# Score and maximum matmuls in 64-row tiles, two heads side by side in two banks

## The edit

A score or maximum matmul contracts only the rows of its own head, within 64 rows, and the even and the odd head's matmuls follow each other into two banks. k_t loses its copies and their zeros. Scores have two pairs of banks instead of three banks, the ring three banks instead of four. One exponential covers both banks of a pair. The causal mask of the maxima, one matmul of 128 rows, becomes two per head of 64 rows. The chunks of maxima of a step are issued as pairs, at two points of it instead of up to four. The prologue's list of maxima is changed to pairs likewise.

```diff
-SCORE_BANKS, RING_BANKS = 3, 4
+SCORE_PAIRS, RING_BANKS = 2, 3
 
 
 def step_parts(e):
 
-
-    w = step_width(e)
-    if w > BANK // 2:
-        return [(p, p + 1, s, s + 1) for s in range(2) for p in range(2)]
-    if w > BANK // 4:
-        return [(0, 2, s, s + 1) for s in range(2)]
-    return [(0, 2, 0, 2)] if e < NSTEP - 1 else [(p, p + 1, 0, 2) for p in range(2)]
+    return [(0, 1), (1, 2)] if step_width(e) > BANK // 2 else [(0, 2)]
...
-                many = min(HG, BANK // w)
-                many = many if many != 3 else 2
-                chunks += [([(h, qt, k0, w) for h in range(h0, h0 + many)], slot) for h0 in range(0, HG, many)]
+                many = 2 if w <= BANK // 2 else 1
+                for slab in range(0, 2, many):
+                    chunks += [([(2 * s + parity, qt, k0, w) for s in range(slab, slab + many)], slot) for parity in range(2)]
...
-CHUNKS_OF = [3, 4, 3, 2, 5, 4, 2, 2, 1, 5, 4, 3]
-assert sum(CHUNKS_OF) == NCHUNK and len(CHUNKS_OF) == NSTEP
-
-
-def chunks_of_step(e):
-    return range(sum(CHUNKS_OF[:e]), sum(CHUNKS_OF[:e + 1]))
+PAIRS_OF = [2, 2, 2, 1, 2, 2, 1, 1, 1, 2, 2, 2]
...
-        select = sb("select", [P, P], BF16)
+        select = sb("select", [P, 2, P], BF16)
...
-        k_t = sb("k_t", [P, 2, 2, 2, L], F32R)
+        k_t = sb("k_t", [P, 2, 2, L], F32R)
...
-        scores = ps("scores", [P, SCORE_BANKS, BANK])
+        scores = ps("scores", [P, SCORE_PAIRS, 2, BANK])
...
-            def take(where, use, i, *read, banks=RING_BANKS):
-
-                at = min(range(banks), key=lambda b: freed[b])
+            def take(where, use, i, *read, banks=RING_BANKS, beside=None):
+
+                at = min((b for b in range(banks) if b != beside), key=lambda b: freed[b])
...
-            def max_chunk(n, g, m, where, banks=RING_BANKS):
-
-                segments, _ = CHUNKS[m]
-                if m == 0:
+            def max_pair(n, g, j, where, banks=RING_BANKS):
+
+                if 2 * j == 0:
                     pe.wait_ge(stack_stored, STACK_ROUNDS * n + STACK_ROUNDS // 2)
-                if m == NCHUNK0:
+                if 2 * j == NCHUNK0:
                     pe.wait_ge(stack_stored, STACK_ROUNDS * (n + 1))
-                to = take(where, "max", m, (max_reduced, NCHUNK * n + m + 1), banks=banks)
-                todo = []
-                for i, (h, qt, k0, w) in enumerate(segments):
-                    todo.append((to[:, i * w:(i + 1) * w], q_t[:, g % 2, h // 2, qt * P:(qt + 1) * P],
-                                 k_t[:, g % 2, h // 2, h % 2, k0:k0 + w]))
-                if k0 + w == (qt + 1) * P:
-                    many = len(segments)
-                    ends = to[:, 0:many * w].rearrange("p (s k) -> p s k", k=w)[:, :, w - P:w]
-                    todo.append((ends, select[:], causal[:].unsqueeze(1).broadcast_to([P, many, P])))
-                for t, (out, a, k) in enumerate(todo):
-                    last = nc.tensor.matmul(out, a, k, start=t == 0, stop=t == len(todo) - 1,
-                                            skip_group_check=True)
-                last.then_inc(max_scores, 1)
+                to = [take(where, "max", 2 * j, (max_reduced, NCHUNK * n + 2 * j + 1), banks=banks)]
+                to += [take(where, "max", 2 * j + 1, (max_reduced, NCHUNK * n + 2 * j + 2), banks=banks,
+                            beside=bank_of[where, "max", 2 * j])]
+                _, qt, k0, w = CHUNKS[2 * j][0][0]
+                many = len(CHUNKS[2 * j][0])
+                diagonal = k0 + w == (qt + 1) * P
+                for i in range(many):
+                    for parity in range(2):
+                        rows = slice(ROWS * parity, ROWS * parity + ROWS_QK)
+                        slab = CHUNKS[2 * j + parity][0][i][0] // 2
+                        last = nc.tensor.matmul(to[parity][:, i * w:(i + 1) * w], q_t[rows, g % 2, slab, qt * P:(qt + 1) * P],
+                                                k_t[rows, g % 2, slab, k0:k0 + w], start=i == 0,
+                                                stop=i == many - 1 and not diagonal, skip_group_check=True)
+                        if i == many - 1 and not diagonal:
+                            last.then_inc(max_scores, 1)
+                if diagonal:
+                    for half, wide in ((0, P), (1, P // 2)):
+                        for parity in range(2):
+                            rows = slice(ROWS * parity, ROWS * (parity + 1))
+                            ends = to[parity][:, 0:many * w].rearrange("p (s k) -> p s k", k=w)[:, :, w - wide:w]
+                            last = nc.tensor.matmul(ends, select[rows, half, :],
+                                                    causal[rows, 0:wide].unsqueeze(1).broadcast_to([ROWS, many, wide]),
+                                                    start=False, stop=half == 1, skip_group_check=True)
+                            if half == 1:
+                                last.then_inc(max_scores, 1)
...
-                for i, (p0, p1, s0, s1) in list(enumerate(step_parts(e)))[first:end]:
+                for i, (s0, s1) in list(enumerate(step_parts(e)))[first:end]:
                     a = PART0[e] + i
                     pe.wait_ge(exp_done, NPART * n + a + 1)
-                    for c, (parity, slab) in enumerate((p, s) for p in range(p0, p1) for s in range(s0, s1)):
-                        last = nc.tensor.matmul(scores[:, a % SCORE_BANKS, c * w:(c + 1) * w],
-                                                k_t[:, g % 2, slab, parity, kt * P:(kt + 1) * P],
-                                                q_t[:, g % 2, slab, q0:q0 + w], start=True, stop=True,
-                                                skip_group_check=True)
+                    for c, slab in enumerate(range(s0, s1)):
+                        for parity in range(2):
+                            rows = slice(ROWS * parity, ROWS * parity + ROWS_ALL)
+                            last = nc.tensor.matmul(scores[:, a % SCORE_PAIRS, parity, c * w:(c + 1) * w],
+                                                    k_t[rows, g % 2, slab, kt * P:(kt + 1) * P],
+                                                    q_t[rows, g % 2, slab, q0:q0 + w], start=True, stop=True,
+                                                    skip_group_check=True)
                     last.then_inc(scores_ready, 1)
...
-                    chunks = list(chunks_of_step(e)) if n1 else []
+                    pairs = list(pairs_of_step(e)) if n1 else []
                     score_step(n, g, e, 0, 1)
-                    for m in chunks[0:1]:
-                        max_chunk(n + 1, g1, m, where)
+                    for j in pairs[0:1]:
+                        max_pair(n + 1, g1, j, where)
...
-                    score_step(n, g, e, 2, 3)
-                    for m in chunks[1:2]:
-                        max_chunk(n + 1, g1, m, where)
+                    for j in pairs[1:2]:
+                        max_pair(n + 1, g1, j, where)
                     if e >= LAG:
                         pv_step(n, g, e - LAG)
                     elif not first:
                         pv_step(n - 1, (g - 1) % GROUPS, NSTEP + e - LAG)
-                    score_step(n, g, e, 3, 4)
...
-                if qk_i == 0:
-                    last = nc.scalar.activation(q_t[:, g % 2, slab, cols], turned[:], ACT.Copy)
-                else:
-                    for parity in range(2):
-                        rows = slice(ROWS * parity, ROWS * (parity + 1))
-                        last = nc.scalar.activation(k_t[rows, g % 2, slab, parity, cols], turned[rows, :], ACT.Copy)
-                last.then_inc(stack_stored, 1)
+                nc.scalar.activation((q_t, k_t)[qk_i][:, g % 2, slab, cols], turned[:], ACT.Copy).then_inc(stack_stored, 1)
...
-                    nc.scalar.activation(prob[:, e % P_RING, p0:p1, s0:s1, 0:w],
-                                         scores[:, a % SCORE_BANKS, 0:many * w].rearrange("p (a s w) -> p a s w", a=p1 - p0, w=w),
+                    nc.scalar.activation(prob[:, e % P_RING, :, s0:s1, 0:w],
+                                         scores[:, a % SCORE_PAIRS, :, 0:(s1 - s0) * w].rearrange("p a (s w) -> p a s w", w=w),
                                          ACT.Exp).then_inc(exp_done, 1)
```

More of the change, by code:

```diff
@@ L49, in step_is_diagonal @@
     return kt >= KPB * qb
-SCORE_BANKS, RING_BANKS = 3, 4
+SCORE_PAIRS, RING_BANKS = 2, 3
 def step_parts(e):
-    w = step_width(e)
-    if w > BANK // 2:
-        return [(p, p + 1, s, s + 1) for s in range(2) for p in range(2)]
-    if w > BANK // 4:
-        return [(0, 2, s, s + 1) for s in range(2)]
-    return [(0, 2, 0, 2)] if e < NSTEP - 1 else [(p, p + 1, 0, 2) for p in range(2)]
+    return [(0, 1), (1, 2)] if step_width(e) > BANK // 2 else [(0, 2)]
 PART0 = [sum(len(step_parts(x)) for x in range(e)) for e in range(NSTEP + 1)]
 NPART = PART0[NSTEP]
-assert NPART % SCORE_BANKS == 0
+assert NPART % SCORE_PAIRS == 0
```

(70 more changed lines are left out.)

## The computation

```python
EMB = 256
H = 16
D = EMB // H
q = _layernorm(q, gq, bq)
k = _layernorm(k, gk, bk)
scores = jnp.einsum('nhld,nhmd->nhlm', q, k) * SM_SCALE
causal = jnp.tril(jnp.ones((L, L), dtype=bool))
scores = jnp.where(causal, scores, NEG)
attn = jax.nn.softmax(scores, axis=-1)
out = jnp.einsum('nhlm,nhmd->nhld', attn, v)
```

## The kernel as it stood

| | |
|---|---|
| time, median of 3 runs | 1139.67 us (1138.38 to 1147.0) |
| span of the profiled execution | 1141.3 us |
| PE busy | 1059.7 us (93%), 7040 matmuls |
| PEld busy | 771.9 us (68%) |
| DVE busy | 691.3 us (61%) |
| ACT busy | 701.2 us (61%) |
| POOL busy | 405.6 us (36%) |
| mean granted TensorE clock | 0.972 |

### Profiler output for the unedited kernel

One profiled execution on the slowest core, in us unless ns is written; L12 is line 12 of the kernel. 1 busy time (PEld: TensorE's weight loads), 2 busy tenths in 40 slices (PEclk: granted clock), 3 DMA queues, 4 the chain that ended last, 5 costly groups with the idle time before them and its releaser, 6 DMA issues. The chain is left out here.

```text
span 1141.3 us, 21805 instructions
## 1 busy us (share of the span) xinstructions
PE 1059.7 (93%) x7040; PEld 771.9 (68%) x7040; DVE 691.3 (61%) x1380; ACT 701.2 (61%) x1448; POOL 405.6 (36%) x406
## 2 busy tenths in 40 slices
PE   2789899998989999889999999985999999999997
PEld 2675566665656666556666666543888888888886
DVE  7576856656676566485665666636455555555542
ACT  2457678676766786667867868764444445445443
POOL 4234415324243253241533533213233333333332
PEclk9699999999989999899999999997999999999999
DMA  1001000001000000100000000003001101101000
GB/s 69 1 2 39 2 2 3 2 2 41 2 1 2 2 3 2 40 2 1 3 2 2 21 1 21 2 2 134 38 1 57 55 0 55 55 0 55 19 15 24
DMA packets 9445, 22.27 MB, mean 20 GB/s; under 512 B 2048, under 2 KB 3712, under 8 KB 9088
## 3 DMA queue, kind: packets, MB, share of 16 engines
q1 hardware_dynamic: 9344, 21.00, 5.2%
HBM read 12.60 MB, written 4.19 MB: 15 GB/s over the span
## 5 line engine op out<-in xcount | busy, mean ns | idle before, releaser
L895 DVE TENSOR_REDUCE maxima<-ring 128x1 f32<-128x512 f32 (+3 forms) x590 | 363.7, 657 | 199.9 <-PE ring L398 197.8
L636 ACT ACTIVATE prob<-scores 128x512 f32<-128x512 f32 (+2 forms) x624 | 327.8, 572 | 114.9 <-PE scores L420 112.1
L420 PE MATMUL scores<-q_t,k_t 128*128 128x512 f32 (+3 forms) x768 | 251.5, 392 | 9.1 <-issue 7.3
L398 PE MATMUL ring<-k_t,q_t 128*128 128x512 f32 (+3 forms) x744 | 237.9, 376 | 7.6 <-DVE maxima L895 7.3
L771 POOL TENSOR_SCALAR_AFFINE_SELECT prob<-prob 128x512 f32<-128x512 f32 x128 | 81.4, 636 | 347.1 <-ACT prob L636 346.1
L420 PEld LDWEIGHTS scores<-q_t,k_t 128*128 128x128 f32 x768 | 128.0, 193 | 101.8 <-ACT prob L636 76.0
L437 PE MATMUL u_ps<-prob,v_one 128*32 128x512 f32 (+3 forms) x1536 | 164.5, 501 | 0.4 <-ACT u_sb L608 0.2
L398 PEld LDWEIGHTS ring<-k_t,q_t 128*128 128x128 f32 x744 | 136.9, 196 | 37.1 <-DVE maxima L895 25.9
L1418 POOL TENSOR_TENSOR h<-h 128x512 f32<-128x512 f32 x64 | 83.0, 1297 | 214.2 <-ACT h L1340 214.2
L1544 DVE TENSOR_TENSOR h_lo<-h,h_hi 128x512 fp32r<-128x512 f32 x64 | 54.5, 851 | 124.1 <-ACT h_hi L1347 124.1
L1336 ACT ACTIVATE h<-h_ps,bias_in 128x512 f32<-128x512 f32 x64 | 44.0, 688 | 107.3 <-PE h_ps L1234 107.3
(11 more groups left out here) (192 smaller groups left out, 2013.7 us busy)
## 6 DMA issues: line engine op xcount, KB each, us to landing
q_t<-max_t SPq DMA_DIRECT2D x256, 2.0 KB
y_dram<-y_sb SPq DMA_DIRECT2D x16, 256.0 KB, 2.0
a_in<-attn SPq DMA_DIRECT2D x7, 512.0 KB, 3.2
f_x_in<-x_dram SPq DMA_DIRECT2D x7, 512.0 KB, 3.9
x_work<-x_dram SPq DMA_DIRECT2D x3, 1024.0 KB, 5.1
x_work<-x_dram SPq DMA_DIRECT2D x3, 512.0 KB, 3.4
w_in_raw<-w_in_dram SPq DMA_DIRECT2D x1, 1024.0 KB, 5.0
w_out_raw<-w_out_dram SPq DMA_DIRECT2D x1, 1024.0 KB, 7.3
```

The source lines that it names most:

```text
L398: last = nc.tensor.matmul(out, a, k, start=t == 0, stop=t == len(todo) - 1, skip_group_check=True)
L420: last = nc.tensor.matmul(scores[:, a % SCORE_BANKS, c * w:(c + 1) * w], k_t[:, g % 2, slab, parity, kt * P:(kt + 1) * P], q_t[:, g % 2, s ...
L636: nc.scalar.activation(prob[:, e % P_RING, p0:p1, s0:s1, 0:w], scores[:, a % SCORE_BANKS, 0:many * w].rearrange("p (a s w) -> p a s w", a= ...
L895: nc.vector.tensor_reduce(maxima[qb][:, slot - KPB * qb, h0:h0 + many], bank(where, "max", m)[:, 0:many * w].rearrange("p (s w) -> p s w", ...
```

## Measured

Slower: a run takes 13.5% more time than it did.

The changed kernel takes 1295.85 us (1294.66 to 1297.1, four runs) beside 1139.03 us before (four runs as well): ratio 1.135, 95% interval 1.129 to 1.140. It is 157 us slower. The attention stage, 68 to 800 us before, now runs to about 955 us; the feed-forward part is unchanged.

What follows compares the result with a forecast made beforehand. The prediction took TensorE to bound the attention stage. Per unit, 8.3 us saved, less about 1.5 for masks and shape changes and 2.5 for the ring, left 4 us, 64 us in all: 1078 us, range 1030 to 1120.

Steps and rivals of the forecast that it cites:

- TensorE bounds the stage: Attention stage, 68 to 800 us: TensorE, busy 688.90 of 732 us, sets the time; ScalarE is busy 519.92, VectorE 464.27.
- Two heads' tiles run side by side: Score and maximum matmuls of even and odd heads overlap in 64 rows each: saves 8.3 us a unit, 133 us at most.
- allowance of 1.5 us for mask matmuls and changes of the array's shape: TensorE, diagonal tiles: 48 mask matmuls a unit instead of about 21, more shape changes a step; costs about 1.5 us a unit.
- The ring waits about 2.5 us a unit: A pair takes two of three banks, each reduction needs 657 ns; TensorE waits for a second bank, about 2.5 us a unit.
- Nothing was said of a change of the clock: Attention stage: the prediction cited a granted clock of 0.97 before the change and gave no term for a different one.
- ScalarE and VectorE don't bound it: ScalarE sheds 50 us of exponentials and 38 us of k_t stores; VectorE has 29 us of work in a 45.75 us unit.
- The way to the other side: Three banks chain maxima, stacks and projections; TensorE waits over 9 us a unit, 1155 us; slower by over 1%: chance 0.11.
- The main sum: Attention's units: gain less the costs given back on TensorE leaves 4 us a unit, 64 us, for a predicted 1078 us.

## Review

### Why the prediction was wrong

The forecast was 1078 us, the time 1295.85 us, 157 us over the kernel before. The main cause is that the maxima of an even and an odd head are issued back to back, into two of only three ring banks, so that TensorE and VectorE take turns instead of overlapping. With the tiles put back to 128 rows the kernel took 1259.84 us; with each bank then taken only before its own head's matmuls, 1223.83 us; and with the two heads' chunks of a step's first pair also issued apart and its second pair moved behind the product with v, 1166.51 us. These last two edits give back 93 us, at a granted clock of 0.96 to 0.97 in all three kernels. They were run over 128 rows only. In the changed kernel itself, VectorE's maximum over a quarter of the columns gave back 159 us (1137.01 us).

The rest of the sum: third bank, chunk sizes, score pairs and long exponentials together, at 128 rows, 25 us (1166.51 against 1141.61 us before, in the same series); and the 64-row tiles, on top of the waits, 36 us (1259.84 to 1295.85). 25, 57, 36 and 36 are 154 us, the loss against 1141.61 us. The terms come from three series, in which the kernel before took 1139.03, 1142.28 and 1141.61 us, its runs lying between 1135.92 and 1147.69 us. The kernels at 1166.51 and 1137.01 us, the one with quartered reductions over 128 rows, the one with doubled matmuls and the old kernel with its ring cut to three banks were run once. These prices hold in this order: with the old places and single chunks, the bank alone took 43 us.

Step by step:

- *TensorE bounds the stage.* True before (42.71 of 43.20 us of a steady unit, a unit that repeats). It ceased to be true of TensorE alone: in the changed kernel's steady unit of 51.30 us it stood idle 5.25 us, and with VectorE's maximum over a quarter of the columns the unit took 40.4 us.
- *Two heads' tiles run side by side, worth up to 8.3 us a unit.* The mechanism was right: a pair of 512-column matmuls took 0.50 us, as a single one had. The term was too large. With VectorE's reductions cut to a quarter in both, so that TensorE waits little for the ring, a unit took 45.0 us over 128 rows and 40.4 us over 64. That is 4.6 us, where the forecast with its allowance of 1.5 us for mask matmuls and changes of the array's shape had 6.8.
- *The ring waits about 2.5 us a unit.* This step failed. It was taken as a price for a bank, and the price lay in the pair. With 128 rows and everything else changed, a steady unit grew from 43.2 to 50.1 us at full clock, 6.9 us, and TensorE's waits for the reductions at the maximum matmuls from 7.3 to 90.2 us in the run. The forecast had 657 ns for a reduction in hand and never put two of them behind one pair: VectorE needs 1.29 us for both, and TensorE, in program order, can't go on past a pair that lacks a bank. The page TensorEngine Tiling (Array Packing) of the Trainium skill, in its section PSUM Bottleneck, says that tiling speeds TensorE up and leaves the evacuation of PSUM as it was. The trace agrees: TensorE's busy time at the maximum matmuls fell from 237.9 to 167.0 us, and VectorE's reductions took 364.5 us against 363.7 before.
- *Nothing was said of a change of the clock.* It was taken from the kernel before, 0.97. In the changed kernel's attention stage it was 0.76, with TensorE busy 768.35 of 887 us. The 64-row tiles are needed for that: over 128 rows, with the same pairs and longer waits (94.8 us of idle time in place of 74.5 at the maximum matmuls), it was 0.97. The page TensorE: Matmul & The Clock Gate of the Trainium skill, in its Part 1, has the clock set by how busy the engine has lately been. This case's busy shares don't order that way, 87% at 0.76 and 84% at 0.97, though a low clock itself stretches busy time, so they are no clean test. So the tiles' saving turned into a loss of 36 us, though the waits were shorter: TensorE's busy time in attention was 768.35 us with the tiles and 715.72 over 128 rows. The untouched product with v rose from 609 to 779 ns, and the last part of a steady unit took 16.6 us at a clock of 0.52, where with every score and maximum matmul issued twice it took 13.5 us at 1.00.
- *ScalarE and VectorE don't bound it.* Right, by their totals: ScalarE's busy time fell from 701.2 to 635.2 us, 66 us where the forecast had 88, since the longer exponentials saved 30.5 us (327.8 to 297.3) and not 50. But VectorE, with 27 us of work in a unit of 51, was still what TensorE waited for, since its work came in lumps.
- *The way to the other side* was named rightly, fill and reduce in turns, at over 9 us a unit and 1155 us, and given too small a chance. By the forecast's own terms 9 us for the ring and 1.5 less 8.3 us are 2.2 us a unit more, which is 1175 us and not 1155; and the clock was left out of it. The main sum has a small slip too: 64 us less are 1076 us, not 1078. Neither bears on the miss.

What it is in the 64-row tiles that lowers the clock stays open. With their matmuls issued twice the mean clock was 0.909, with short reductions 0.919, with 128 rows 0.970: more streaming and less waiting each helped, and neither alone was enough. Open as well is what spread chunks would bring with 64-row tiles, and how much of the 57 us each of the two moves gives.

### What to carry to other kernels

When tiles are paired so that they can run side by side, the pair also asks for two free buffers at once and hands the reader two at once; with a ring of three that turns overlap into turns, and a reader busy half the time can still set the pace. Cost such a change by the time from the fill of a pair to the release of its second bank, not by the busy share of the reader. And when matmuls are made smaller or less deep, take the granted clock as a quantity that the change can move, and price the work that stays on the engine at the lower clock too. Two runs of equal length don't show that nothing between them counts: a cost and a gain can cancel, and a comparison of the two stretch by stretch shows it.

### What the runs showed of the hardware

- Two matmuls over 50 rows each, in the two 64-row tiles and in two banks, took 0.50 us together for 512 columns at a clock of 1.00, and 0.79 us at 0.50.
- The granted clock moved between its two levels, 2.4 and 1.2 GHz, over and over in the kernel with 64-row tiles (0.76 in the attention stage), and hardly in the same kernel over 128 rows (0.97), although TensorE waited more there. Before one fall TensorE had been busy 25.15 of 28 us.
- The low clock cost time: with every score and maximum matmul issued twice, units of the same work took 56.9 us at a mean clock of 0.95, 60.6 at 0.88 and 65.0 at 0.81.
